# A causal mask on the diagonal score blocks: added by VectorE in PSUM instead of by mask products on TensorE

**Profiler page.** The page is one execution under the profiler, slowest core; times in us unless marked ns, Lnnn a source line. Parts: engine busy times, 40 slices in busy tenths (PEclk is TensorE's granted clock), DMA queues, the critical chain, the costliest instruction groups (busy, mean ns, idle before and its releaser), DMA issues.

```text
span 1212.7 us, 20304 instructions
## 1 busy us (share of the span) xinstructions
PE 1032.3 (85%) x6080; PEld 639.7 (53%) x6080; DVE 704.0 (58%) x1581; ACT 584.7 (48%) x1337; POOL 533.7 (44%) x470
## 2 busy tenths in 40 slices
PE   7899999997899799999999889788988619998930
PEld 4455555553554356555555545434545408887830
DVE  7755575558351656655576424665567725666638
ACT  1555655554451356555565541455555305665620
POOL 3544664455160156544664200001023775777750
PEclk9899999999899899999999989888889758999975
DMA  6021202120120221221201130070011665655527
GB/s 216 23 63 50 59 28 66 45 66 23 45 63 5 70 67 28 61 66 44 66 22 54 54 114 27 0 315 0 1 36 37 273 219 170 183 172 181 138 88 272
DMA packets 80387, 106.46 MB, mean 88 GB/s; under 512 B 12780, under 2 KB 70970, under 8 KB 79681
## 3 DMA queue, kind: packets, MB, share of 16 engines
q1 hardware_dynamic: 68800, 86.44, 22.3%
q0 software_dynamic: 9216, 17.08, 4.0%
q10 hardware_dynamic: 2304, 2.10, 0.5%
HBM read 84.19 MB, written 46.01 MB: 107 GB/s over the span
## 4 chain that ended last, share of the span: by engine, by line
PE 62%; DVE 15%; issue 7%; ACT 6%; DMA 4%; POOL 4%; SPq 1%; DVEq 0%; POOLq 0%; ACTq 0%
PE scores L588 12%; PE bank L626 10%; PE bank L611 8%; PE bank L556 5%; PE bank L550 4%; PE scores L760 4%; DVE nmax L1382 3%; DMA yg<-ysb,dest 3%; PE scores L1022 3%; DVE x L1854 2%; POOL xs L515 2%; PE scores L1012 2%; PE scores L592 2%; PE bank L821 2%; PE bank L840 2%
## 5 line engine op out<-in xcount | busy, mean ns | idle before, releaser
L476 POOL TENSOR_TENSOR qk<-t 32x512 f32<-32x512 f32 x248 | 314.4, 1268 | 330.9 <-DVE t L1376 288.1
L1055 ACT ACTIVATE pt<-bank 128x512 f32<-128x512 f32 (+3 forms) x320 | 148.2, 505 | 202.3 <-PE bank L611 201.9
L1382 DVE TENSOR_REDUCE nmax<-scores 128x1 f32<-128x128 f32 (+7 forms) x256 | 183.3, 753 | 99.3 <-PE scores L592 98.4
L1047 ACT ACTIVATE probs<-scores,nmax 128x128 f32<-128x128 f32 (+7 forms) x256 | 188.0, 742 | 77.6 <-DVE nmax L1382 75.3
L588 PE MATMUL scores<-qk 64*128 64x512 f32 (+3 forms) x768 | 164.2, 533 | 24.1 <-ACT probs L1047 13.6
L611 PE MATMUL bank<-ident,probs 128*128 128x128 f32 x1152 | 169.0, 279 | 16.6 <-DVE pt L1389 9.8
L611 PEld LDWEIGHTS bank<-ident,probs 128*128 128x128 f32 x1152 | 130.4, 143 | 59.6 <-issue 30.4
L537 POOL DMA_INDIRECT yg<-ysb,dest x128 | 126.1, 985 | 48.5 <-issue 27.1
L626 PE MATMUL bank<-pt,v 128*64 128x512 f32 (+3 forms) x768 | 132.8, 495 | 0.2 <-ACT pt L1055 0.2
L550 PE MATMUL bank<-xT,wbuf 128*128 128x512 f32 x256 | 120.2, 593 | 1.4 <-DVE xT L1491 1.4
L588 PEld LDWEIGHTS scores<-qk 64*128 64x128 f32 x768 | 64.9, 190 | 78.0 <-issue 47.6
(11 more groups left out here) (242 smaller groups left out, 1395.1 us busy)
## 6 DMA issues: line engine op xcount, KB each, us to landing
xs<-in_blank SPq DMA_DIRECT2D x16, 1056.0 KB, 6.4
x<-xs SPq DMA_DIRECT2D x128, 132.0 KB, 2.2
inv_b<-inv SPq DMA_DIRECT2D x64, 128.0 KB, 3.0
vals<-yg SPq DMA_DIRECT2D x16, 512.0 KB, 10.8
wbuf<-in_wqkv SPq DMA_DIRECT2D x16, 384.0 KB, 3.5
xb<-in_x SPq DMA_DIRECT2D x2, 1024.0 KB, 7.4
inv<-rsT SPq DMA_DIRECT2D x128, 1.0 KB
x<-xb SPq DMA_DIRECT2D x2, 1024.0 KB, 4.4
```

The source lines that it names most:

```text
L476: pool.tensor_tensor(qk[at:at + 32, u, PARTS[j] // 2, cols], t1[rows, j % 2], t2[rows, j % 2], ALU.add).then_inc(s_rot, 1)
L1047: act.activation(probs[:, n % PROBS, 0:(k + 1) * P], scores_of(k, hh), ACT.Exp, bias=nmax[:, n:n + 1], accum_out=rs[:, n:n + 1]).then_inc( ...
L1055: act.activation(turned(k, hh, c, n), turned_bank(idx, n), ACT.Copy).then_inc(s_ev["act"], 1)
L1382: dve.tensor_reduce(nmax[:, n:n + 1], scores_of(k, hh), axis=AX, op=ALU.max, negate=True).then_inc(s_mx, 1)
```

**Timings so far.**

| | before |
|---|---|
| time, median of 3 runs | 1213.56 us (1212.7 to 1218.08) |
| time of the profiled execution, and its span | 1214.5 us, 1212.7 us |
| PE busy | 1032.3 us (85%) |
| DVE busy | 704.0 us (58%) |
| ACT busy | 584.7 us (48%) |
| POOL busy | 533.7 us (44%) |
| mask products (L592) | 256, from 25.2 to 707.4 us |
| row maxima (L1382) | 256, 183.3 us busy |
| PE busy from 60 to 200 us | 138.48 of 140 us |
| DVE busy from 60 to 200 us | 81.41 of 140 us |

**Computes.**

```python
q, k = (apply_rope(q), apply_rope(k))
dots = jnp.einsum('bhid,bhjd->bhij', q, k) * scale
causal = jnp.triu(jnp.ones((n, n), dtype=bool), 1)
dots = jnp.where(causal, -jnp.finfo(dots.dtype).max, dots)
attn = jax.nn.softmax(dots, axis=-1)
out = jnp.einsum('bhij,bhjd->bhid', attn, v)
```

**Modification.** PE's score products now end the accumulation themselves. DVE adds the same bf16 mask to the diagonal block of each head in the bank, in place, both heads ahead of the first row maximum of the tile; each row maximum waits for its own head's add. The mask's load has a semaphore of its own.

```diff
@@ scores (PE) @@
                 for c in range(0, (k + 1) * P, HALF):
                     w = min(HALF, (k + 1) * P - c)
-                    diag = c <= k * P < c + HALF
                     for hh in range(2):
                         rows = slice(64 * hh, 64 * (hh + 1))
                         last = pe.matmul(sc[:, score_bank(k, hh, c), 0:w], qk[rows, u, 0, k * P:(k + 1) * P], qk[rows, u, 1, c:c + w],
-                                         start=True, stop=not diag)
-                    if diag:
-                        for hh in range(2):
-                            last = pe.matmul(sc[:, score_bank(k, hh, c), w - P:w], ident_b[:], causal_b[:], start=False, stop=True)
+                                         start=True, stop=True)
                 last.then_inc(s_s, 1)
@@ row_max (DVE) @@
-                dve.wait_ge(s_s, PB * TT + k + 1)
+                if hh == 0:
+                    dve.wait_ge(s_s, PB * TT + k + 1)
+                    bank, cols = score_bank(k, 0, k * P), slice(k % 4 * P, (k % 4 + 1) * P)
+                    for h in range(2):
+                        block = sc[:, bank + 2 * h, cols]
+                        dve.tensor_tensor(block, block, causal_b[:], ALU.add).then_inc(s_cut, 1)
+                dve.wait_ge(s_cut, (PB * TT + k) * 2 + hh + 1)
                 n = 2 * k + hh
                 dve.tensor_reduce(nmax[:, n:n + 1], scores_of(k, hh), axis=AX, op=ALU.max, negate=True).then_inc(s_mx, 1)
@@ loads (SP), waits @@
-            load([(ident_b[:], t["ident_b"]), (causal_b[:], t["causal_b"])], s_identb)
+            load([(ident_b[:], t["ident_b"])], s_identb)
+            load([(causal_b[:], t["causal_b"])], s_causal)
...
-            pe.wait_ge(s_identb, 16 * 2)
+            pe.wait_ge(s_identb, 16)
...
+                if b == 0:
+                    dve.wait_ge(s_causal, 16)
                 for n in range(4):
                     row_max(b * PAIRS, n // 2, n % 2)
```

More of the change, by code:

```diff
@@ L169, in build_program @@
         ctx2 = ExitStack()
-        s_warm = sem("s_warm"); s_xa = sem("s_xa"); s_identb = sem("s_identb")
+        s_warm = sem("s_warm"); s_xa = sem("s_xa"); s_identb = sem("s_identb"); s_causal = sem("s_causal"); s_cut = sem("s_cut")
         s_ident = sem("s_ident"); s_angle = sem("s_angle"); s_wo = sem("s_wo")
```

**After the run.** Slower: a run takes 1.2% more time than it did.

The change makes the kernel slower: 1228.3 us median (1226.96 to 1230.07, 4 runs) against 1213.13 us (1211.38 to 1218.08, 4 runs), a ratio of 1.012, 95% interval 1.0101 to 1.014. The spans of the profiled executions are 1225.2 and 1212.7 us, 12.5 us apart.

A forecast was written before the change was run, and what follows sets the result against it. TensorE, almost never idle, was taken to wait only for short turns through DVE and ACT. Losses of 1.05 and 0.15 less 0.6 gained: 0.6 us a pair, 10 over 16, plus 1, giving 1223 us (range 1207 to 1234).

The forecast's parts named there:

- Adds at an estimated 0.28 us each: On DVE ahead of a tile's first row maximum: one 128x128 add takes 0.28 us, two take 0.57.
- Three waiting turns: After tiles 4, 6 and 7, where TensorE already waits: each turn 0.35 us longer, 1.05 us a pair.
- Tile 3: Its maxima queue behind four DVE instructions in self-attention: perhaps 0.15 us lost a pair.
- Five tiles whose turn is hidden: Turns behind projections and value products: TensorE's shorter stream gains 0.12 us each, 0.6 us a pair.
- over 16 pairs, and some 1 us more where DVE also normalises: Self-attention total: net 0.6 us slower a pair, 10 us over 16, plus 1 us at the second sequence's normalisation.
- strongest way to the other side: Waiting turns have unseen slack, only TensorE's shorter stream counts: kernel near 1201 us; chance of over 0.5% faster 0.14.

**Why the prediction was right, and which step missed.**

The kernel got slower, as forecast, and the time, 1228.3 us against 1213.1, lies in the range (1207 to 1234); the forecast, 1223, was 5 us short. The main cause of the outcome: the two mask adds put 0.53 us between scores and the first row maximum, of which the missing mask products give 0.21 back, and in three of eight query tiles TensorE waits for the end of that turn. In a pair of heads of the steady part its waits there grew from 0.12, 0.29 and 0.07 us to 0.52, 0.69 and 0.47. With the adds made for those three tiles alone (4, 6 and 7) the kernel took 1231.8 us, against 1214.2 for the kernel before beside it; with the adds made for the other five alone it took 1211.3, although DVE is then busier.

- Adds at an estimated 0.28 us each, 0.57 for both: right. One took 294 ns, both 0.50 us, and the first maximum started 0.53 us behind the first add. The Trainium skill, "VectorE: DVE Perf Modes", section "The TRN2 errata — SBUF-src ops pay a fixed extra latency per instruction", gives (N + 151) / 0.96 ns for an fp32 tensor-tensor add and calls it exact at 512 and 2048 columns; carried to 128 columns that is an estimate of 291 ns. The trace agrees within 3 ns, for an add of a bf16 mask onto f32 scores in PSUM.
- Three waiting turns, after tiles 4, 6 and 7, at 0.35 us each, 1.05 a pair: right. They measured 0.32, 0.31 and 0.33, together 0.96. The waits that picked them were read too large: 0.36 and 0.26 us stand on rows of the weight load, and TensorE's own idle time there was 0.12 and 0.07 us. Even that little meant that the turn had no slack.
- Tile 3, whose maxima would queue on DVE, at 0.15 us: it was 0.05. The maxima do queue, but the projection in front of the transposes hid nearly all of it.
- Five tiles whose turn is hidden, with 0.12 us gained in each by the shorter stream, 0.6 a pair: right in sum and wrong inside. Three gave 0.07 us each and two 0.22, together 0.65. The 0.12 was read at one place, where transposes follow the mask products, and they take 0.05 us longer without them; where value products follow, the next start stood 0.21 us behind the mask products.
- So every pair was put at +0.6 us, and each of the eleven in the steady part came to +0.39 (39.02 for 38.63 us); with the pair behind the normalisation the twelve gave 4.8 us, not 7. (The forecast's own terms add up to 1224 us rather than 1223.)
- The step that failed is "over 16 pairs, and some 1 us more where DVE also normalises": it treated the pairs as alike. The start, the pair in which DVE normalises the second sequence, the step to the second sequence and the last pair cost 2.16, 2.30, 2.01 and 1.83 us, 8.3 in all, where the prediction had about 3.4 (four times 0.6 and the 1 extra). Two things differ there. At the start and in the pair with the normalisation DVE is busy when scores arrive (in that pair one wait of TensorE for it grew from 2.80 to 3.53 us), and in the last pair no projections are left to fill the turns, so adds are hidden less. And TensorE's granted clock, where 1.00 is 2.4 GHz and a lower mean has a part at 1.2 GHz in it, was lower in each (0.84 for 0.87, 0.94 for 0.97, 0.92 for 0.94, 0.92 for 0.96); by TensorE's busy time, which rose or hardly fell there although work had gone, the clock took an estimated 4.1 of the 8.3 us. The prediction had no term for the clock. The other twelve came out 2.4 us cheaper than forecast and these four 4.9 us dearer, so the two errors partly made up for each other.
- The forecast's strongest way to the other side, 1201 us with only the shorter stream counting, did not happen, but its gain is real: with no mask on any engine the kernel took 1196.9 us, 17 less. Adds of zeros alone, put on top of the mask products, cost 33 us.

What stays open: how the 8.3 us divide between lower clock and exposed adds is estimated from one execution of each kernel, and that the adds caused the lower clock is not shown. With no mask at all, so without any add, the start ran at 0.83, and the pair with the normalisation took 1.6 us longer than before, with a clock of 0.66 over 10 us; so that interval's 2.3 us are the least certain. The kernel before itself took 1211.2 to 1219.1 us over 13 executions. The 4.4 us of the eleven steady pairs, all at a clock of 1.00, are free of this.

**What to carry to other kernels.**

Work taken from a full engine is a gain only where that engine's stream is what ends last. Before moving it, list the points where the full engine waits, however short (here three waits, 0.07 to 0.29 us, in 38.6), and see whether the new place lies in the turn that ends there: the moved work then costs its whole duration at each (0.53 us), less what the old place took of the same turn (0.21). Split the move by such places: here moving the mask of five of eight tiles gained 0.57 us a pair of heads, and the other three had to keep it. Of the 6 us of eleven such pairs the whole kernel kept about 3 (1211.3 for 1214.2 us).

**What was not expected of the hardware.**

Taking out two bf16 products of 128 columns gave 0.07 us where f32 transposes follow (the next start stood 0.12 us behind) and 0.22 us where f32 value products follow (0.21 us behind). And TensorE's granted clock changed in the middle of the kernel, at places where it had idle time in the kernel before too: in the last pair it was 1.00 before, up to the last 4 us, and after the change 5 us in the middle of the pair ran at 0.77, while steady pairs with waits of 0.5 to 0.7 us, three in 39 us, stayed at 1.00.
